# The reciprocals of the first attention's softmax sums: a power on GpSimd in place of a reciprocal on VectorE

## The edit

The sums `rs` of a unit have 32 values in each of 128 partitions. Their reciprocals `rinv` are now made on GpSimd, as `rs` to the power of a column of minus ones, directly ahead of the normalising product. VectorE no longer makes them; before it overwrites a buffer of sums it waits until GpSimd has read it.

```diff
+        minus_one = sb("minus_one", 1)
...
+            pool.memset(minus_one[:, :], -1.0).then_inc(bits_placed, 1)
...
+            pool.wait_ge(bits_placed, PACKED + 3)
+
             def normalise(u):
+                pool.wait_ge(rs_ready, u + 1)
+                pool.tensor_tensor(rinv[:, u % 2, :], rs[:, u % 2, :], free(minus_one[:, :], (0, 32)), ALU.pow)\
+                    .then_inc(rinv_ready, 1)
                 pool.wait_ge(rinv_ready, u + 1)
                 pool.tensor_tensor(p1[:, u % 2, :, 0:NTOK], p1[:, u % 2, :, 0:NTOK],
                                    free(rinv[:, u % 2, :], (1, 32), (0, NTOK)), ALU.mult).then_inc(norm_done, 1)
...
                 if 1 <= i < NU + 1:
                     u = i - 1
                     dve.wait_ge(exp_done, u + 1)
+                    if u >= 2:
+                        dve.wait_ge(rinv_ready, u - 1)
                     dve.tensor_reduce(rs[:, u % 2, :], p1[:, u % 2, :, 0:NTOK], AX_X, ALU.add).then_inc(rs_ready, 1)
-                    dve.wait_ge(rs_ready, u + 1)
-                    if u >= 2:
-                        dve.wait_ge(norm_done, u - 1)
-                    dve.reciprocal(rinv[:, u % 2, :], rs[:, u % 2, :]).then_inc(rinv_ready, 1)
                 if i < NU:
                     soft_in(i)
```

## The computation

```python
h = _L0_tok_ref(x, L0_tok_W, L0_tok_b, L0_tok_pos_emb)          # (128, 16, 256)
h = jnp.concatenate([cls_tok broadcast, h], axis=1)             # (128, 17, 256)
...
scores = jnp.einsum('bhqd,bhkd->bhqk', q, k) / np.float32(np.sqrt(HD))   # 17 x 17 per image and head
attn = jax.nn.softmax(scores, axis=-1)
out = jnp.einsum('bhqk,bhkd->bhqd', attn, v)
...
h = h + out @ wo.T
h = h + _L0_ffn_ref(_layernorm(h), ...)                          # the second attention
```

## The kernel as it stood

| | before |
|---|---|
| time, median of 3 runs | 348.16 us (347.39 to 351.61) |
| time of the profiled execution | 349.29 us |
| span of the profiled execution | 347.5 us |
| busy, whole span: PE / DVE / ACT / POOL | 291.2 / 253.0 / 188.5 / 151.4 us |
| busy from 82 to 155 us (first attention): PE / DVE / ACT / POOL | 61.37 / 64.12 / 45.72 / 36.03 us of 73.00 |
| mean granted TensorE clock from 82 to 155 us, of full speed | 0.53 |

### Its profile

The page is one execution under the profiler, slowest core; times in us unless marked ns, Lnnn a source line. Parts: engine busy times, 40 slices in busy tenths (PEclk is TensorE's granted clock), DMA queues, the critical chain, the costliest instruction groups (busy, mean ns, idle before and its releaser), DMA issues.

```text
span 347.5 us, 15468 instructions
## 1 busy us (share of the span) xinstructions
PE 291.2 (84%) x6548; PEld 238.7 (69%) x6548; DVE 253.0 (73%) x550; ACT 188.5 (54%) x419; POOL 151.4 (44%) x196
## 2 busy tenths in 40 slices
PE   0999998986769999989985489999979887975686
PEld 0878685833547776768873489989979886953375
DVE  2276759885969999976884787878887885672475
ACT  1042255447646676734884277877868674560420
POOL 2649000003544555320542424786676766882200
PEclk9999999999555555557996589999999999898999
DMA  6999680001224441000000489979989899613614
GB/s 196 329 391 406 95 345 2 0 1 48 72 74 146 148 146 47 25 2 3 2 0 0 143 277 293 282 241 279 295 271 273 263 298 310 187 32 74 239 63 196
DMA packets 48205, 56.40 MB, mean 162 GB/s; under 512 B 17660, under 2 KB 44956, under 8 KB 47644
## 3 DMA queue, kind: packets, MB, share of 16 engines
q1 hardware_dynamic: 41684, 52.03, 46.3%
q10 hardware_dynamic: 5896, 1.48, 1.9%
q0 software_dynamic: 576, 2.23, 1.9%
HBM read 45.04 MB, written 7.81 MB: 152 GB/s over the span
## 4 chain that ended last, share of the span: by engine, by line
SPq 34%; PE 29%; DVE 13%; issue 12%; DMA 5%; ACT 4%; POOL 2%; POOLq 0%; DVEq 0%; ACTq 0%
SPq L592 22%; SPq L499 7%; PE ps L1691 7%; PE ps L1745 6%; PE ps L1639 5%; SPq L538 4%; PE ps L1662 4%; PE ps L1954 3%; DVE ring L1141 2%; DMA r<-pair_rows,idx 2%; DMA ring<-wsplit 1%; DMA r<-in_w 1%; DVE r L1134 1%; PE ps L1735 1%; SPq L573 1%
## 5 line engine op out<-in xcount | busy, mean ns | idle before, releaser
L1554 PE MATMUL ps<-r 128*128 128x256 f32 x192 | 46.1, 397 | 8.8 <-DMA r<-in_x 8.8
L1554 PEld LDWEIGHTS ps<-r 128*128 128x128 f32 x192 | 37.8, 200 | 14.5 <-issue 8.7
L660 POOL TENSOR_TENSOR r<-r,own_head 128x544 f32<-128x544 f32 x16 | 18.3, 1146 | 49.0 <-ACT r L814 48.3
L962 ACT ACTIVATE r<-ps 128x448 f16<-128x448 f32 (+1 forms) x55 | 29.9, 570 | 17.7 <-PE ps L1794 17.0
L1821 PE MATMUL ps<-r,ring 128*128 128x68 f16 x840 | 31.9, 197 | 7.7 <-DMA ring<-wsplit 7.4
L1821 PEld LDWEIGHTS ps<-r,ring 128*128 128x128 f16 x840 | 30.3, 98 | 10.7 <-DMA ring<-wsplit 8.1
L752 POOL TENSOR_TENSOR r<-r,quad 128x476 f16<-128x476 f16 x38 | 37.3, 1005 | 0.6
L667 POOL TENSOR_TENSOR r<-r,rinv 128x544 f32<-128x544 f32 x16 | 18.3, 1141 | 33.4 <-DVE rinv L1227 33.4
L1691 PE MATMUL ps<-r 17*32 17x34 f32 x2048 | 28.9, 247 | 4.4 <-issue 1.3
L1691 PEld LDWEIGHTS ps<-r 17*32 17x32 f32 x2048 | 24.7, 140 | 10.1 <-issue 10.1
L1794 PE MATMUL ps<-pairs_of,r 128*128 128x112 f16 x340 | 26.4, 227 | 4.6 <-DVE pairs_of L1373 2.6
(11 more groups left out here) (185 smaller groups left out, 685.2 us busy)
## 6 DMA issues: line engine op xcount, KB each, us to landing
ring<-wsplit SPq DMA_DIRECT2D x140, 192.0 KB, 3.3
r<-in_x SPq DMA_DIRECT2D x3, 1536.0 KB, 17.4
r<-in_w SPq DMA_DIRECT2D x4, 768.0 KB, 6.6
wsplit<-ring SPq DMA_DIRECT2D x16, 192.0 KB, 2.1
r<-r SPq DMA_DIRECT2D x14, 136.0 KB, 2.0
r<-in_x SPq DMA_DIRECT2D x4, 384.0 KB, 8.5
h<-in_pos SPq DMA_DIRECT2D x1, 1536.0 KB, 13.0
out<-h SPq DMA_DIRECT2D x3, 512.0 KB, 2.6
```

What stands on the lines that cost most here:

```text
L962: nc.scalar.activation(dst, src, ACT.Copy).then_inc(fill_act, 1)
L1554: mm = pe.matmul(bank((n - 1) % 2, 0, D), xT[:, c, k, i * P:(i + 1) * P], tokw[:, k, :], start=k == 0, stop=k == PKT - 1)
```

## Expected

The prediction took TensorE to pace the first attention before, and the ring after: 1.03 us more per unit, 16.5 us over 16 units, plus some 3 us; 348.2 + 19.5, about 368 us, range 349 to 402 us.

## Measured

Change in run time: +20.3%.

With the change the kernel takes 419.46 us (median of four runs, 417.1 to 422.79); the kernel before, on the same chip, takes 347.77 us. The ratio is 1.2029, 95% interval 1.1944 to 1.2114: 71.7 us more. The prediction was 368 us, with a range up to 402 us. The direction was right; the time lies outside the range. Medians here count every execution, while ratios leave out those more than 1.5% above the fastest of their kernel, so a ratio can differ by some tenths of a per cent from that of the two medians.

A forecast was written before the change was run, and what follows sets the result against it.

The forecast's parts named there:

- the ring: First attention, each unit: sum 0.68, power x, normalising product 1.14, transpose 1.23, hand-overs 0.1; 3.15 + x us in all.
- the limit: First attention: a power on GpSimd stays hidden up to 0.97 us, 22 ns an element, twelve times a plain operation.
- nothing from VectorE: First attention: removing 16 reciprocals, 5.6 us of VectorE work, brings little, since TensorE paces the stage at 4.12 us a unit.
- the price of the power: GpSimd in the first attention: a power is thirty plain steps, 54 ns an element, about 2.0 us.
- The beginning and end of the stage: Start and finish of the first attention, where the power has nothing beside it: some 3 us more.
- The other way that the prediction named: First attention: power hardly dearer than a plain product, 0.32 us, hidden; near 347.5 us, within 2%, chance 0.22.

## Looking back

### Why the prediction was right in its direction and wrong in its size

**The main cause.** The first attention works in 16 units of 8 images, one after another. For each unit GpSimd's power takes 5.42 us for 32 elements in each partition, where VectorE's reciprocal took 0.35 us. The power lies in a ring: VectorE sums a unit, GpSimd raises the sums to the power, GpSimd multiplies the unit by the result, VectorE transposes the product, and only then does VectorE sum the next unit. So each unit pays the whole ring, 8.59 us in place of 4.12, and 16 x 4.47 = 71.5 us of the 71.7 us measured. With a product of the same operands in the place of the power the instruction took 0.24 us, and the kernel was no slower than before (ratio 0.9938, interval 0.9887 to 0.9989). That is shown, not only argued.

**What held: the ring.** The prediction said that these four steps form a ring, because the next sum stands behind the transpose in VectorE's order, and it put the ring at the power plus 3.15 us. The runs gave the power plus 3.17 us with the power on 4, 16 and 32 of the 32 sums in a partition, VectorE's reciprocal making the rest (units of 4.18, 6.07 and 8.59 us). With the sum moved ahead of the transpose, which cuts the ring, a unit fell to 7.65 us, GpSimd's own work.

**What held: the limit.** The prediction put the longest power that stays hidden behind TensorE's work at 0.97 us. The product of 0.24 us was hidden. A power of 1.01 us, on 4 of the 32 sums, made a unit 4.18 us, just over TensorE's 4.11, and a kernel with a ratio of 1.0036 (0.9982 to 1.0089).

**What held: nothing from VectorE.** The prediction said that 5.6 us less work on VectorE bring little, as TensorE paces the stage. With the product in place of the power VectorE had no reciprocals, and units still took TensorE's 4.11 us.

**What failed: the price of the power.** The prediction took the power for thirty plain steps of 1.8 ns, 54 ns an element and 2.0 us in all. The 1.8 ns came from GpSimd's additions and multiplications; the thirty was a guess, and no run shows of what steps a power is made. The powers on 4, 16 and 32 sums took 1.01, 2.90 and 5.42 us, that is 0.38 us and 157 ns an element. So this term of the sum is 2.7 times too small. The upper end of the range, 402 us, was built on about 4 us for the power, so the measured power lies beyond it too (4 us give 400 us by the prediction's own sum).

**The beginning and end of the stage.** The prediction added 3 us for them on top of 16 full units. The end is real, but it is the sixteenth unit: from the first sum to the last there are 15 steps, which took 65.9 us more, and behind the last sum, where the power stands alone, it was 5.1 us more. With 5.42 us for the power the prediction's formula gives a ring of 8.57 us and, without the 3 us, 348.2 + 16 x (8.57 - 4.12) = 419.4 us, and 422.4 us with them. That 419.4 comes so near to the 419.46 us measured is partly luck, as single executions lay between 417.1 and 422.79 us.

**What the rows could and could not say.** The trace before had no power in it. Its rows gave the limit well, 22 ns an element or twelve times a plain operation, but nothing that tells thirty steps from ninety. The other way that the prediction named, a power hardly dearer than a plain product and a time within 2%, is out: the power took 22.7 times as long as the product. A range that took the open price seriously would have had a far higher upper end: each 10 ns an element are 0.32 us a unit and 5.1 us of the kernel.

The Trainium skill, "GPSIMD Engine Reference", section "Elementwise — side-by-side cycle accounting", states 4497 ns for an addition of 2,048 elements on GpSimd against 2293 ns on VectorE, a ratio of 1.96. By that page an element costs 4497 / 2048 = 2.2 ns on GpSimd, which is an estimate; the product of 544 elements at 1.14 us, 2.1 ns an element, is close to it. The ratio comes out lower here: in the trace before, the product of 544 elements that spreads the keys of a unit took GpSimd 1.112 us (median of sixteen) and VectorE 0.726 us (one), 1.53 times. Neither ratio carries over to power against reciprocal, which is 5.42 to 0.35 us, over 15 times.

### What to carry to other kernels

Before an operation goes to another engine, price that very operation there, with a short run if no row has it; an addition's price on that engine tells only what one may hope for. Then draw the ring: what waits for the moved instruction, and what stands behind that waiter in its own engine's order. An engine that is half idle in the profile (GpSimd worked 36 of 73 us in this stage before the change) has room for work, but not for latency in such a ring: here the ring without the power took 3.17 us of the 4.12 us of a unit, so the room was 0.95 us, and what went over it was paid 16 times.

### What the runs showed of the hardware that was not expected

GpSimd's power with two tensor operands, here fp32 sums in 128 partitions and a column of minus ones read again and again, takes 0.38 us and 157 ns for each element of a partition (1.01, 2.90 and 5.42 us at 4, 16 and 32 elements), 22.7 times a product of the same shape and operands (0.24 us at 32). All 16 powers of the stage took 5.41 to 5.45 us, although each unit has the sums of other images. Whether another exponent, other values or a form with a scalar exponent would take as long was not tried.
